# Attention heads taken in pairs on every engine, and a reordered decode and normalisation in the experts

## What was changed

In attention every engine's loop goes over pairs of heads. TensorE does the scores of both heads, the values of the pair two slots back, the transposes of the pair one slot back, and then the slot's projection. The last transpose of queries and keys (g = 3) moves from slot 11 to slot 12, ahead of the projection there. ScalarE splits raw and square, and takes affine between them; VectorE has a new order. In the experts decode finishes one bank before it begins the other, and the statistics of the layer norm stand ahead of the difference in slot 7.

```diff
-        QK_SLOTS, R_SLOTS, TURN_SLOTS = (0, 2, 4, 6), (2, 4), (6, 8, 10, 11)
+        QK_SLOTS, R_SLOTS, TURN_SLOTS = (0, 2, 4, 6), (2, 4), (6, 8, 10, 12)
...
@@ VectorE, step @@
+                for s in range(0, HEADS, 2):
...
+                    if prev and s - 2 in R_SLOTS:
+                        normalise(*b, R_SLOTS.index(s - 2))
+                    if prev and s - 2 == U_SLOTS[0]:
+                        residual(*b, 0)
+                    if here:
+                        row_max(16 * i + s, s % 4)
+                        row_max(16 * i + s + 1, (s + 1) % 4)
+                    if prev and s - 2 == U_SLOTS[1]:
+                        residual(*b, 1)
...
+                    if (prev or s >= 2) and (here or s < 2):
+                        prob_lo(16 * i + s - 2, 0)
+                        prob_lo(16 * i + s - 1, 1)
+                    if (prev or s > 2) and (here or s <= 2):
+                        out_sum(*((hj, par) if s > 2 else before(hj, par)), OUT_SLOTS[s])
+                    if proj and s - 2 in TURN_SLOTS[:3]:
+                        qk_hi(*n, TURN_SLOTS.index(s - 2))
+                        qk_lo(*n, TURN_SLOTS.index(s - 2))
+                    if prev and s == 12:
+                        statistics(*b, 0)
+                    if proj and s == TURN_SLOTS[3]:
+                        qk_hi(*n, 3)
+                        qk_lo(*n, 3)
+                    if prev and s == 14:
+                        statistics(*b, 1)
+                        finish(*b, 0)
+                        finish(*b, 1)
...
@@ TensorE, scores @@
+                for k in range(2):
+                    pe.matmul(SB[k][:, P:3 * P], idb[:], mskb[:], start=True, stop=False, skip_group_check=True)
+                for k in range(2):
+                    r, c, out = (s + k) // C, (s + k) % C, SB[k]
...
@@ TensorE, step @@
+                for s in range(0, HEADS if here else 14, 2):
                     if here:
                         if s % C == 0:
                             pe.wait_ge(s_stack[s // C], STACK * (i + 1))
                         if prev or s >= 2:
-                            pe.wait_ge(s_exp, g - 1)
+                            pe.wait_ge(s_exp, 16 * i + s)
                         scores(s)
...
+                            values(e, b[1], h, k)
+                    if (prev or s >= 2) and (here or s < 2):
+                        for k in range(2):
+                            turn_prob(16 * i + s - 2 + k, (s - 2 + k) % 4, k)
+                    if proj and s == TURN_SLOTS[3]:
+                        pe.wait_ge(s_val, 4 * n + 2)
+                        if prev:
+                            pe.wait_ge(s_res, 2 * i - 1)
+                        turn(*nxt, 3)
...
@@ experts, VectorE, step @@
                 for s in range(N):
+                    if prev and s == 7:
+                        statistics(*before(hj, par), 0)
+                        statistics(*before(hj, par), 1)
                     if (prev or s >= 1) and (here or s < 1):
                         differ(N * i + s - 1, par if s else 1 - par, prev or s >= 2)
...
                         if s == 7:
-                            statistics(*b, 0)
-                            statistics(*b, 1)
                             finish(*b, 0)
                             finish(*b, 1)
...
@@ experts, TensorE, decode @@
+                for k in range(2):
+                    if k == 0:
+                        pe.wait_ge(s_hhi, e + 1)
+                    if guard:
                         pe.wait_ge(s_diff, 2 * e - 1 + k)
...
+                    if k == 0:
+                        pe.wait_ge(s_hlo, e + 1)
+                    for c, (out, ds) in enumerate(halves):
+                        last = pe.matmul(out, dec_hi[:, n, ds], lo, start=False, stop=c == 1, skip_group_check=True)
+                    last.then_inc(s_dec, 1)
```

More of the change, by code:

```diff
@@ L189, in self_attention @@
         s_store = [sem(f"stored{k}") for k in range(2)]
-        OUT_SLOTS = {6: 0, 8: 1, 10: 2, 12: 3, 14: 4, 0: 5, 2: 6, 4: 7}
-        SUM_SLOTS = {7: 0, 9: 1, 11: 2, 13: 3, 15: 4, 1: 5, 3: 6, 5: 7}
-        QK_SLOTS, R_SLOTS, TURN_SLOTS = (0, 2, 4, 6), (2, 4), (6, 8, 10, 11)
+        OUT_SLOTS = {4: 0, 6: 1, 8: 2, 10: 3, 12: 4, 14: 5, 0: 6, 2: 7}
+        QK_SLOTS, R_SLOTS, TURN_SLOTS = (0, 2, 4, 6), (2, 4), (6, 8, 10, 12)
         U_SLOTS, U_BANK = (10, 12), (1, 0)
@@ L359, in raw, with square @@
                 act.activation(qkn[:, g], PB[g % 2][:], ACT.Copy).then_inc(s_raw, 1)
+            def square(hj, par, g):
+                n = 2 * hj + par
                 act.wait_ge(s_raw, 4 * n + g + 1)
@@ L396, in step @@
             def step(hj, par, prev, here, proj):
-                for s in range(HEADS if here else 6):
-                    if (prev or s >= 3) and (here or s < 3):
-                        prob_hi(earlier(hj, par, s, 3)[0], (s - 3) % 2)
+                i = 2 * hj + par
+                for s in range(0, HEADS if here else 8, 2):
+                    is_turned = (prev or s >= 2) and (here or s < 2)
                     if here:
[L401 to L405, removed]
+                        exponent(16 * i + s, par, s)
+                    if is_turned:
+                        prob_hi(16 * i + s - 2, 0)
+                    if proj and s == TURN_SLOTS[3]:
+                        affine(*after(hj, par), 3)
+                    if here:
+                        exponent(16 * i + s + 1, par, s + 1)
+                    if is_turned:
+                        prob_hi(16 * i + s - 1, 1)
+                    if (prev or s > 2) and (here or s <= 2):
+                        low_rows(*((hj, par) if s > 2 else before(hj, par)), OUT_SLOTS[s])
+                    if prev and s - 2 in R_SLOTS:
+                        out_hi(*before(hj, par), R_SLOTS.index(s - 2))
                     if proj:
@@ L409, in step @@
                             raw(*n, QK_SLOTS.index(s))
+                        if s in TURN_SLOTS[:3]:
+                            affine(*n, TURN_SLOTS.index(s))
+                        if s in QK_SLOTS:
+                            square(*n, QK_SLOTS.index(s))
                         if s in V_SLOTS:
                             value_hi(*n, V_SLOTS.index(s))
-                        if s in TURN_SLOTS:
-                            affine(*n, TURN_SLOTS.index(s))
             for k in range(4):
@@ L422, in _ @@
                 raw(0, 0, g)
+                square(0, 0, g)
             act.wait_ge(s_cols, 2)
@@ L517, in step @@
             def step(hj, par, prev, here, proj):
[L518 to L539, removed]
@@ L540, in step @@
+                i = 2 * hj + par
+                for s in range(0, HEADS, 2):
                     if prev:
                         b = before(hj, par)
[L542 to L545, removed]
+                    if proj:
+                        n = after(hj, par)
+                    if prev and s - 2 in R_SLOTS:
+                        normalise(*b, R_SLOTS.index(s - 2))
+                    if prev and s - 2 == U_SLOTS[0]:
+                        residual(*b, 0)
+                    if here:
+                        row_max(16 * i + s, s % 4)
+                        row_max(16 * i + s + 1, (s + 1) % 4)
+                    if prev and s - 2 == U_SLOTS[1]:
+                        residual(*b, 1)
+                    if prev and here and s == 0:
+                        value_lo(hj, par, 1)
+                    if prev and s == 0:
+                        reciprocals(*b)
+                        widen(*b)
+                    if proj and s - 2 == V_SLOTS[0]:
+                        value_lo(*n, 0)
+                    if proj and s - 2 in QK_SLOTS:
+                        variance(*n, QK_SLOTS.index(s - 2))
+                    if (prev or s >= 2) and (here or s < 2):
+                        prob_lo(16 * i + s - 2, 0)
+                        prob_lo(16 * i + s - 1, 1)
+                    if (prev or s > 2) and (here or s <= 2):
+                        out_sum(*((hj, par) if s > 2 else before(hj, par)), OUT_SLOTS[s])
[11 more added lines that the diff above has]
+                        finish(*b, 1)
@@ L603, in scores @@
             def scores(s):
[L604 to L610, removed]
+                for k in range(2):
+                    pe.matmul(SB[k][:, P:3 * P], idb[:], mskb[:], start=True, stop=False, skip_group_check=True)
+                for k in range(2):
+                    r, c, out = (s + k) // C, (s + k) % C, SB[k]
+                    q, keys = stack[:, 0, r, c], stack[:, 1, r, c]
+                    pe.matmul(out[:, 0:2 * P], q[:, P:T], keys, start=False, stop=False, skip_group_check=True)
+                    pe.matmul(out[:, 2 * P:3 * P], q[:, 0:P], keys[:, 0:P], start=False, stop=True, skip_group_check=True).then_inc(s_sc, 1)
             def turn_prob(g, slot, k):
@@ L651, in step @@
                 n = i + 1
-                for s in range(HEADS if here else 13):
```

(42 more changed lines are left out.)

## The program it belongs to

```python
# attention, per batch; h = 16 heads, s = 32
k, q = _ln((x @ Wk.T) by head, kln), _ln((x @ Wq.T) by head, qln)
v = x @ Wv.T
attn = softmax(where(causal, -inf, q k^T / sqrt(s)))
x = _layernorm(x + (attn v) @ Wu.T)
# experts, per batch
h = relu(x @ W_enc[n] + b_enc[n]); recon = h @ W_dec[n] + b_dec[n]     # n = 0..7
top1 = argmin over n of mean((recon - x)^2)
mid = relu(x @ W_down[top1] + b_down[top1])
x = _layernorm(x + x @ W_base + b_base + mid @ W_up[top1] + b_up[top1])
```

## Where the time went without the edit

| what | before |
|---|---|
| median of 3 runs | 4099.85 us (4096.94 to 4102.41) |
| the profiled execution | 4092.94 us, span 4091.1 us |
| PE busy | 3814.9 us (93%) |
| DVE busy | 2825.7 us (69%) |
| ACT busy | 2746.4 us (67%) |
| POOL busy | 2020.0 us (49%) |
| attention, 100 to 1460 us: PE, DVE, ACT busy | 1278.88, 1085.99, 1048.91 us |
| experts, 3090 to 4080 us: PE, DVE, ACT busy | 949.72, 533.72, 740.34 us |

### One profiled run, no edit

The page is one execution under the profiler, slowest core; times in us unless marked ns, Lnnn a source line. Parts: engine busy times, 40 slices in busy tenths (PEclk is TensorE's granted clock), DMA queues, the critical chain, the costliest instruction groups (busy, mean ns, idle before and its releaser), DMA issues. The chain is left out here.

```text
span 4091.1 us, 81919 instructions
## 1 busy us (share of the span) xinstructions
PE 3814.9 (93%) x25920; PEld 3393.8 (83%) x25920; DVE 2825.7 (69%) x5986; ACT 2746.4 (67%) x7632; POOL 2020.0 (49%) x2048
## 2 busy tenths in 40 slices
PE   5999999999999968999999999999869999999998
PEld 4878888887888757888888888888759998999997
DVE  4777877787788766777777777777645555555555
ACT  4777777777777754555555555555557777777776
POOL 5566556655665533555555555555423333333332
PEclk9999999999999989999999999999879999999999
DMA  3544454445445524454454454454421111111111
GB/s 105 112 110 92 100 120 103 92 105 120 98 92 111 119 77 133 111 127 124 110 137 118 110 138 110 114 134 110 103 80 50 50 50 51 54 50 54 57 50 45
DMA packets 146101, 391.60 MB, mean 96 GB/s; under 512 B 20084, under 2 KB 24820, under 8 KB 144244
## 3 DMA queue, kind: packets, MB, share of 16 engines
q1 hardware_dynamic: 146052, 390.99, 38.1%
HBM read 139.25 MB, written 50.86 MB: 46 GB/s over the span
## 5 line engine op out<-in xcount | busy, mean ns | idle before, releaser
L1671 ACT ACTIVATE e_diff<-e_diff,e_dcol 128x256 f32<-128x256 f32 x1024 | 508.5, 500 | 159.5 <-DVE e_diff L1721 158.9
L1721 DVE TENSOR_TENSOR e_diff<-e_recon_bank,e_xT 128x512 f32<-128x512 f32 x512 | 329.3, 685 | 381.4 <-PE e_recon_bank L1859 375.2
L1033 ACT ACTIVATE r_sT_hi<-r_scores 128x384 fp32r<-128x384 f32 x512 | 252.2, 493 | 448.9 <-DVE r_scores L1142 446.4
L1629 POOL TENSOR_TENSOR e_h_lo<-e_h,e_h_hi 128x256 fp32r<-128x256 f32 x256 | 201.6, 788 | 557.3 <-ACT e_h L1664 557.3
L378 ACT ACTIVATE a_prob<-a_scores,a_nmax 128x256 f32<-128x256 f32 x512 | 244.5, 478 | 305.4 <-DVE a_nmax L465 301.1
L1151 DVE TENSOR_TENSOR r_sT_lo<-r_scores,r_sT_hi 128x384 fp32r<-128x384 f32 x512 | 281.9, 551 | 163.2 <-ACT r_sT_hi L1033 163.1
L314 POOL TENSOR_TENSOR a_rstd<-a_var,a_power 128x16 f32<-128x16 f32 x128 | 386.9, 3023 | 10.0
L45 PE MATMUL a_proj<-a_w_hi,a_xt_hi 128*128 128x512 f32 x768 | 323.6, 421 | 67.0 <-DVE a_w_lo L565 32.4
L479 DVE TENSOR_TENSOR a_pT_lo<-a_probT,a_pT_hi 128x384 fp32r<-128x384 f32 x512 | 282.0, 551 | 79.6 <-ACT a_pT_hi L385 79.6
L1142 DVE TENSOR_TENSOR r_scores<-r_scores,r_mtab 128x256 f32<-128x256 f32 x512 | 218.1, 426 | 163.0 <-PE r_scores L1309 162.9
L46 PE MATMUL a_proj<-a_w_lo,a_xt_hi 128*128 128x512 f32 x768 | 305.3, 398 | 0.0
(11 more groups left out here) (251 smaller groups left out, 14140.8 us busy)
## 6 DMA issues: line engine op xcount, KB each, us to landing
a_stack<-a_qkT SPq DMA_DIRECT2D x384, 256.0 KB, 5.1
r_stack<-r_qkT SPq DMA_DIRECT2D x384, 256.0 KB, 4.3
r_xbuf<-x SPq DMA_DIRECT2D x65, 512.0 KB, 6.9
a_xt_raw<-xT SPq DMA_DIRECT2D x33, 512.0 KB, 7.6
r_ct_raw<-ctxT SPq DMA_DIRECT2D x33, 512.0 KB, 4.7
a_xtok<-x SPq DMA_DIRECT2D x32, 512.0 KB, 8.2
x<-a_x_sb SPq DMA_DIRECT2D x32, 512.0 KB, 5.9
x<-r_xbuf SPq DMA_DIRECT2D x32, 512.0 KB, 3.0
```

Source lines behind the costliest of these rows:

```text
L1033: act.activation(sT_hi[:, k], SB[k][:, 0:3 * P], ACT.Copy).then_inc(s_shi, 1)
L1671: last = act.activation(diff[:, k, c * T:(c + 1) * T], diff[:, k, c * T:(c + 1) * T], ACT.Square, bias=dcol[:, at:at + 1], accum_out=sq[:, ...
L1721: dve.tensor_tensor(diff[:, k], RB[k][:], xT[:, par, 2 * k:2 * k + 2].rearrange("p c t -> p (c t)"), ALU.subtract).then_inc(s_diff, 1)
```

## A guess before measuring

TensorE was taken to set the pace in attention and the experts: 4100 - 83 - 25 + 75, about 4067 us, 8 times in 10 between 4000 and 4140 us; faster 0.57, same 0.12, slower 0.31.

## Measured

Change in run time: +2.3%.

The changed kernel takes 4197.55 us (median of 4 runs, 4185.56 to 4199.81) against 4100.0 us for the kernel before (median of 4 runs): a ratio of 1.0232, with a 95% interval of 1.0212 to 1.0253. It is slower by 98 us.

A forecast was written before the change was run, and what follows sets the result against it.

The forecast's parts named there:

- Removed waits in attention: Attention: pairs cover TensorE's waits before the x projections, output projection and transposed reciprocals, removing about 83 us over 31 batches.
- The experts: Experts: the decode products' wait for VectorE's differences mostly goes, saving about 25 us over 32 batches.
- The new wait for the stack: Attention, slots 12 and 14: about 3 us left for 5.4 us of loads, adding 2.4 us a batch, 75 us in all.
- way to slower: Attention: VectorE already behind at slot 12, exposing 5.4 us in 31 batches, 167 us, ending about 4159 us; slower 0.31.

## Looking back

### Why the prediction was wrong

The main cause of the measured outcome: in slots 12 and 14 of attention VectorE's list is so ordered that the last parts of the next batch's queries and keys, and behind them the next row maxima, come too late. TensorE then stands still 4.9 us in each batch for the loads of the stack (the buffer from which the scores take queries and keys, filled by DMA) and runs for a while at the lower clock. The number that shows it: with nothing changed but VectorE's order in those two slots, the kernel with its pairs took 4017.3 us in place of 4197.55 us, 0.9795 of the kernel before in place of 1.0232.

Point by point:

- Removed waits in attention, put at 83 us: right in kind. The waits ahead of the projections of x, the output projection and the transposed reciprocals went from 24.1 us in 400 us to 0.0. A small one ahead of the transposes of queries and keys (4.4 us in 400 us) came in. What was left as a gain once VectorE's order was mended is 46 us of attention (1380.6 against 1426.7 us), with 31.4 us of such new waits in it.
- The experts, put at 25 us: right. The stage fell from 1050.8 to 1020.1 us, and with the experts' part alone the kernel took 4064.5 us against 4102.63.
- The new wait for the stack, put at 2.4 us a batch and 75 us in all: this is the step that failed, by its size. It measured 4.9 us a batch (nine waits between 600 and 1000 us) and 149.9 us in all. The forecast had set 7 us of VectorE's work against 10 us of TensorE's two slots, as if both began together and VectorE never paused. The work was right (8.8 us from the residual to the last low part, less 2.1 us of standing still, is 6.7 us), and so nearly were the slots (11.1 us, from the scores of slot 12 to where the wait begins). But VectorE began its list 1.9 us after TensorE began the slot, and stood still 0.83 and 1.29 us inside it for ScalarE's high parts, since those come only behind exponentials that need VectorE's own maxima, the second also behind an affine step of 0.79 us. 1.9 + 8.8 = 10.7 us against 11.1: nearly the whole time of the loads lay open. The forecast's way to slower, with VectorE already behind at slot 12 and the whole 5.4 us exposed in each batch, had described just this, at 4159 us; it was given too small a chance.
- Half the clock behind the wait: put at nothing, and even the way to slower, which fell 39 us short of 4197.55 us, lacked it. Over attention TensorE needed 1369.0 us of busy time at a mean clock of 0.94, against 1329.75 us at 0.99 before and 1317.1 us at 0.99 with the two chains mended, for the same products: 39 and 52 us.
- The wait under the wait: left out too. With the loads made independent of the queries and keys, so that the stack never had to be waited for, the kernel still took 4138 us, for the exponentials were late twice a batch, by 2.4 and 2.1 us in one of them. With the parts of the last two transposes moved early, 4078 us; only with the statistics and a normalisation moved as well, 4017 us.

With 75 us more for the wait and 39 us for the longer busy time, the forecast of 4067 us becomes about 4181 us, an estimate that leaves 16 us to the measured time; the new waits ahead of the transposes (8.6 and 6.9 us between 77 and 1500 us) are of that size.

That late loads alone do such harm was seen from the other side: in the kernel before, with heads one by one, moving one cast and one subtraction two slots later on VectorE took it to 4243 us from 4093 in a single run, with 4.7 us a batch at the same wait.

What stays open is the split between the two chains, the loads and the exponentials: their waits overlap, so 59 us for the loads alone and the rest for both together depends on the order in which they are mended. Two other ways out were not tried: to put the last transpose back into slot 11 on TensorE, and to change ScalarE's order, which set the 2.1 us that VectorE stood still. How the clock would have gone had TensorE had other products to do during the wait was not tried either.

### What to carry to other kernels

When work is regrouped into larger units, cost the chain and not the sum: begin each engine's list where that engine really is when the slot opens, add its waits for the others, and put first what another engine or a DMA waits for. A transfer that had just enough room before (here 5.4 us) is the first to show when its producer slips; here 4.9 us of it came to lie open. Behind a long wait look for the next shorter one before promising its whole length, and add what TensorE loses at the lower clock afterwards.

### What the runs showed of the hardware

TensorE's lower clock followed waits of a few microseconds in the middle of a stage. In the changed kernel it cost 52 us of busy time (against the kernel with both chains mended) beside 149.9 us of waits for the stack, about a third. The mean granted clock from 600 to 1000 us fell with the length of TensorE's longest wait in that stretch: it was 0.94 in the changed kernel (longest wait 5.0 us); 0.96 with the last parts moved ahead of the sum and the statistics (3.2 us); 0.98 with the loads independent of the queries and keys (2.5 us); 0.99 with the last parts moved ahead of the second low part of the probabilities (2.0 us); and 1.00 with both chains mended (1.1 us).

VectorE's busy share hid the trouble. Its order set the waits in attention while it was busy 305 of 400 us (76%) after the change, less than the 318 us (80%) before; over the whole, longer stage its busy time rose, from 1137.25 to 1180.76 us.
